# Context and norm products of an attention stage as products of 32 columns of the array

## What was changed

A context product of 64 columns becomes two of 32 columns with the same moving operand, so four lie side by side. The same is done to the norm products. The norm items `n` leave the stream of projections; each runs behind `context(t)` of a fixed step, after its sums: those of a pair behind steps 10, 12, 14 and 15 (in the last two pairs that are prepared, 10, 12, 15 and 16). Each still takes the bank that the next long item wants. `m` moves by one product. The helper `place` and the other items are as before.

```diff
+    TAIL = {}
+
+    def put_tail(s, t):
+        TAIL[t] = new_item(*s)
+        ENDS[t].append(TAIL[t])
+
-    def fill(base, seq, inside, steps):
+    def fill(base, seq, inside, steps, behind):
+        at = [base]
+
+        def reach(t):
+            while at[0] < t:
+                if at[0] - base in behind:
+                    put_tail(behind[at[0] - base], at[0])
+                at[0] += 1
 
         tot = sum(NMM[i[0]] * COST[i[0]] for i in list(seq) + list(inside.values()))
         k = 0
         for s in seq:
+            reach(base + k * steps // tot)
             item = new_item(*s)
             for m in range(NMM[s[0]]):
+                reach(base + k * steps // tot)
                 place(item, m, base + k * steps // tot)
...
+        reach(base + steps)
...
-        inside = {(("k", P, 2), 10): ("n", P, 0), (("k", P, 3), 10): ("n", P, 1)}
+        behind = {10: ("n", P, 0), 12: ("n", P, 1)}
         if g < NSG:
-            inside[(("v", g, vt), 26)] = ("n", P, 2)
-            inside[(("v", g, vt + 1), 22)] = ("n", P, 3)
-            inside[(("v", g, vt + 2), 26)] = ("m", P, 0)
-            fill(p * SPP, qk + [("v", g, vt + j) for j in range(VT // 2)], inside, SPP)
+            behind[14], behind[15] = ("n", P, 2), ("n", P, 3)
+            inside = {(("v", g, vt + 2), 27): ("m", P, 0)}
+            fill(p * SPP, qk + [("v", g, vt + j) for j in range(VT // 2)], inside, SPP, behind)
         else:
-            fill(p * SPP, qk, inside, 13)
-            for b, t in ((2, 15), (3, 16)):
-                short = new_item("n", P, b)
-                place(short, 0, p * SPP + t)
-                place(short, 1, p * SPP + t)
+            fill(p * SPP, qk, {}, 13, behind)
+            put_tail(("n", P, 2), p * SPP + 15)
+            put_tail(("n", P, 3), p * SPP + 16)
...
                 elif kind == "n":
-                    ins = e.matmul(ps[m * 64:m * 64 + 64, :], bones, sq[m][:, (b % 2) * 512:(b % 2) * 512 + 512],
-                                   start=True, stop=True)
+                    for h in range(2):
+                        r = m * 64 + h * 32
+                        ins = e.matmul(ps[r:r + 32, :], bones[:, h * 32:h * 32 + 32],
+                                       sq[m][:, (b % 2) * 512:(b % 2) * 512 + 512], start=True, stop=True)
...
                 for h in range(2):
-                    c = (kt * 2 + pl) * 128 + h * 64
-                    e.matmul(psc[h * 64:h * 64 + 64, off:512], V[g % 2][:, c:c + 64],
-                             expb[t % 2][:, h * 1024 + at:h * 1024 + at + 512 - off],
-                             start=(kt == 0), stop=(kt == 4 * qb + 3))
+                    for i in range(2):
+                        r = h * 64 + i * 32
+                        c = (kt * 2 + pl) * 128 + r
+                        e.matmul(psc[r:r + 32, off:512], V[g % 2][:, c:c + 32],
+                                 expb[t % 2][:, h * 1024 + at:h * 1024 + at + 512 - off],
+                                 start=(kt == 0), stop=(kt == 4 * qb + 3))
...
             context(t)
+            if t in TAIL:
+                run_item(TAIL[t], 0, NMM["n"])
```

## The program it belongs to

```python
xn = _layernorm(x)                                   # x: (8, 2048, 2048)
q = rope((xn @ wq_w.T + wq_b).reshape(B, L, 32, 64))
k = rope((xn @ wk_w.T + wk_b).reshape(B, L, 32, 64))
v = (xn @ wv_w.T + wv_b).reshape(B, L, 32, 64)
scores = einsum('bnqh,bnkh->bnqk', q, k) / 8         # causal mask
attn = softmax(scores)
s = einsum('bnqk,bnkh->bnqh', attn, v).reshape(B, L, 2048) @ wo_w.T + wo_b
x1, x2 = xn @ quantize(w1).T, xn @ quantize(w2).T    # hidden 5632
g = silu((sigmoid(x1) * x2) @ quantize(w3).T)
out = x + s * g
```

## The kernel as it stood

| | before |
|---|---|
| median of 3 runs | 3375.58 us (3374.69 to 3515.91) |
| the profiled execution's own time | 3372.55 us |
| its span, slowest core | 3370.7 us |
| spans of the 8 cores | 3347.4 to 3370.7 us |
| PE busy | 3238.1 us (96%) |
| DVE, ACT, POOL busy | 1504.7, 904.2, 239.1 us |
| L804 context products | 1280, 184.6 us busy |
| attention stage, 300 to 1240 us: PE busy | 902.96 of 940.00 us |
| the same stretch: DVE, ACT busy | 473.75, 575.51 us |
| granted TensorE clock there | 0.99 |

### One profiled run, no edit

One profiled execution on the slowest core, in us unless ns is written; L12 is line 12 of the kernel. 1 busy time (PEld: TensorE's weight loads), 2 busy tenths in 40 slices (PEclk: granted clock), 3 DMA queues, 4 the chain that ended last, 5 costly groups with the idle time before them and its releaser, 6 DMA issues.

```text
span 3370.7 us, 50733 instructions; the slowest of 8 cores (3347.4 to 3370.7 us)
## 1 busy us (share of the span) xinstructions
PE 3238.1 (96%) x18550; PEld 1456.4 (43%) x18852; DVE 1504.7 (45%) x1816; ACT 904.2 (27%) x1189; POOL 239.1 (7%) x277
## 2 busy tenths in 40 slices
PE   4899999999999978999999999999999999999999
PEld 3434444444444422444444444444444444444444
DVE  6445455555554542224555555455555545451111
ACT  3356665566666554000000000000000000000000
POOL 1111111111111110000000000000000001110000
PEclk9789999999999997999999999999999999999999
DMA  8466657656565672324554445344444447674443
GB/s 220 100 154 160 161 152 166 169 158 159 156 163 150 170 195 69 75 56 175 175 173 169 169 169 170 128 132 137 132 134 134 137 135 231 226 222 148 146 149 120
DMA packets 260787, 517.82 MB, mean 154 GB/s; under 512 B 120512, under 2 KB 154944, under 8 KB 239552
## 3 DMA queue, kind: packets, MB, share of 16 engines
q1 hardware_dynamic: 128160, 391.32, 36.3%
q0 software_dynamic: 25488, 58.21, 9.5%
q10 hardware_dynamic: 106896, 65.03, 6.8%
HBM read 459.91 MB, written 56.10 MB: 153 GB/s over the span
## 4 chain that ended last, share of the span: by engine, by line
PE 87%; DMA 4%; issue 3%; DVE 2%; ACT 2%; SPq 1%; POOL 1%; DVEq 0%; ACTq 0%; POOLq 0%
PE px L850 36%; PE po L870 17%; PE ring L729 12%; PE ring L751 6%; PE sc L782 4%; PE ring L734 4%; PE psc L804 4%; PE psc L813 2%; DMA gch<-w 2%; DMA bvb<-bv 1%; ACT expb L634 1%; SPq L417 1%; POOL sq L1166 1%; DMA qs<-qe 1%; PE po L881 1%
## 5 line engine op out<-in xcount | busy, mean ns | idle before, releaser
L850 PE MATMUL px<-XNT,wb 128*128 128x512 bf16 x5519 | 1210.1, 379 | 7.2 <-DVE small L1117 1.2
L850 PEld LDWEIGHTS px<-XNT,wb 128*128 128x128 bf16 x5632 | 551.0, 98 | 665.7 <-issue 1.7
L634 ACT ACTIVATE expb<-sc,small 128x1024 bf16<-128x1024 f32 (+2 forms) x640 | 595.7, 982 | 433.6 <-PE sc L782 416.3
L729 PE MATMUL ring<-XNT,Wqk 128*128 128x512 bf16 x1939 | 483.9, 390 | 14.7 <-issue 7.9
L659 ACT ACTIVATE sgb<-px 128x512 f32<-128x512 f32 x176 | 105.1, 597 | 1307.7 <-PE px L850 1307.7
L1103 DVE TENSOR_TENSOR hidb<-sgb,px 128x512 bf16<-128x512 f32 x176 | 121.0, 688 | 569.2 <-PE px L850 569.0
L870 PE MATMUL po<-w3a,hch 128*128 128x512 bf16 x1380 | 304.3, 380 | 5.3 <-DVE w3a L1012 3.8
L729 PEld LDWEIGHTS ring<-XNT,Wqk 128*128 128x128 bf16 x2048 | 185.0, 99 | 281.9 <-issue 120.0
L870 PE MATMUL po<-w3b,hch 128*128 128x512 bf16 x1293 | 283.6, 379 | 1.4
L734 PE MATMUL ring<-Wv,XNT 128*128 128x256 bf16 x2048 | 263.5, 279 | 19.4 <-DVE small L928 7.5
L734 PEld LDWEIGHTS ring<-Wv,XNT 128*128 128x128 bf16 x2048 | 194.4, 100 | 93.0 <-issue 67.7
(11 more groups left out here) (74 smaller groups left out, 1734.1 us busy)
## 6 DMA issues: line engine op xcount, KB each, us to landing
gch<-w SPq DMA_DIRECT2D x176, 512.0 KB, 5.0
stg<-w SPq DMA_DIRECT2D x88, 1024.0 KB, 7.3
g<-w SPq DMA_DIRECT2D x44, 1024.0 KB, 6.3
hch<-hid_sc SPq DMA_DIRECT2D x64, 704.0 KB, 5.1
hid_sc<-hidb ACTq DMA_DIRECT2D x176, 128.0 KB, 3.6
w3s<-w SPq DMA_DIRECT2D x88, 256.0 KB, 4.0
w3s<-w POOLq DMA_DIRECT2D x88, 256.0 KB, 5.5
xs<-x SPq DMA_DIRECT2D x16, 1024.0 KB, 15.2
```

What stands on the lines that cost most here:

```text
L634: e.activation(expb[t % 2][:, h * 1024:h * 1024 + w], sc[h][:, 0:w], AF.Exp, bias=negm[p % 2][:, h:h + 1], scale=0.125).then_inc(a_ex, 1)
L729: ins = e.matmul(ps[:, :], Wqk[a % 2][:, c:c + 128], XNT[:, (b * DT + m) * 512:(b * DT + m) * 512 + 512], start=first, stop=last)
L850: ins = e.matmul(pp[u % 4][:, :], wb[i % 4][:, dt * 128:(dt + 1) * 128], XNT[:, (lb * DT + dt) * 512:(lb * DT + dt) * 512 + 512], start=(d ...
```

## A guess before measuring

TensorE was taken to set the pace in attention, busy 902.96 of 940.00 us. Savings of 38 us (tile shape) and 13 us (norms) made about 51 us off 3375.6; predicted 3326 us, range 3311 to 3362.

## Timing with the edit

Change in run time: -0.89%.

| | before | after |
|---|---|---|
| median | 3375.27 us | 3345.19 us |
| ratio of the times, 95% interval | 1 | 0.9911 (0.9888 to 0.9933) |
| the profiled execution's own time | 3372.55 us | 3344.67 us |
| its span, slowest core | 3370.7 us | 3342.9 us |
| spans of the 8 cores | 3347.4 to 3370.7 us | 3317.0 to 3342.9 us |

The change takes 30 us off, 0.9%, clear of the measurement. The last row needs a word, as the rest of the text goes by it. From the start of the first scores product of each step one reads how the 320 steps follow each other. Pairs 1 to 12 (of 0 to 15) are 240 steps without the start and the end of the stage; their time is given as the mean of the 8 cores of one profiled execution (the cores took 878.0 to 883.0 us before and 854.0 to 866.1 us after), while whole executions of one kernel differ by some 20 us.

The account below looks back on a forecast made before the run.

Parts of the forecast that it names:

- Changing the tile's shape between context and sums: Attention steps: each change of tile shape costs about 0.12 us; removing one in each of 320 steps saves 38 us.
- four products of 32 columns run side by side: Context products: the passes stay two of 512 columns, now with four products side by side.
- The doubled weight loads hide: Context products: twice the weight loads should hide, as those of the sums do, adding no time.
- The feared other side: Context: four weights don't run in one pass or loads show; 0.2 us or more a step, 3425 us; chance of slower 0.05.
- A norm behind the sums costs 0.22 us less: Norms moved out of the stream: no slower product and no extra cut there; 60 x 0.22 = 13 us saved.
- The waits change by plus or minus 3 us: Waits around norms, 8 us before: some go, but norms near the preceding item's eviction may wait for VectorE; plus or minus 3.
- only the time from group to group counts: Attention stage: TensorE busy 902.96 of 940.00 us and waits small, so the time between starts of matmul groups counts.

## Review

### Why the prediction was right or wrong

The forecast was 3326 us with a range of 3311 to 3362, about 51 us off the time; measured were 3345.19 us, 30 us off. Direction and range held, the size was 1.7 times too large (the sum of 51 us gives 3324.6 us, not 3326).

- **Changing the tile's shape between context and sums costs about 0.12 us a step, 38 us in all, and four products of 32 columns run side by side: right.** From the start of the context to the start of the sums it took 0.44 instead of 0.55 us, in short steps 0.18 instead of 0.29, so the price is 0.11 us whatever the length of the products. With the context part alone 240 steps took 24.0 us less, which makes 32 us for all 320. The Trainium skill, "TensorEngine Tiling (Array Packing)", section "Tiling Modes", says that a change of the tiling mode drains TensorE; the 0.11 us that went with the change of shape agree.
- **The doubled weight loads hide: right.** Two passes of 0.215 us are 0.43, and the eight products with their loads took 0.44 us. The feared other side, in which each step pays 0.2 us, did not come.
- **A norm behind the sums costs 0.22 us less, 13 us in all: right for the products, and not in the time.** A norm adds 0.21 us in the trace, one pass. But the norms' part alone took only 4.2 us off 240 steps, where 48 norms are worth 10.6.
- **The waits change by plus or minus 3 us: this is the step that failed.** It looked at the waits next to the norms, which indeed shrank (the wait for the eviction before a norm is 1.6 us). It didn't follow what else a norm releases, and took from the small waits of the old kernel that only the time from group to group counts. The context's wait for the causal mask went from 2.3 us to 18.3 us in the profiles of the slowest cores, and nearly all the lost time lies where the last step but one of a pair has its context.

The main cause of the smaller gain: in even pairs the mask of step 18 comes too late, and PE begins that step's context 2.3 us later than it could, since the chain of work that ends in this mask starts 1.9 us later against the steps, the steps are shorter, and the chain runs through a burst of weight loads. The chain is norm, square of `q`, rotation, gamma sum, gamma load, spread of the sums, swap of `k`, rotation, mask. Before the change the mask ended 1.1 us before the context began (21.79 and 22.91 us after the scores of step 14, means over six even pairs and 8 cores). The change did two things to it. Its start, the second norm, moved by 1.86 us against the steps (from -1.79 to 0.07), and the steps behind got shorter, so that the scores of step 19 came 0.97 us sooner. The mask now ended at 23.62, while PE would have been ready at 21.85. The burst, six or seven loads mostly of 256 KB in even pairs and four in odd ones, was there before as well: the swap landed 6.2 us after its last issue had ended, in both kernels.

With the whole change and only the weight loads held back until that rotation, the swap landed 2.0 us after its last issue had ended, the last stretch of even pairs, from the scores of step 19 to those of the next pair, took 4.04 instead of 6.52 us, and 240 steps took 836.6 us instead of 859.9. The same hold-back in the kernel before gave 877.7 instead of 880.0 us. So between two kernels without the collision the change is worth 41.1 us in 240 steps, as much as its products promise, and with the collision 20.1 us. Putting the second norm alone back into the stream, which undid 1.30 of its 1.86 us, got back 7.9 of the 23.3 us. With the context part alone, where the burst is in full and all norms are in their old places, that last stretch took 4.37 us. So neither the burst nor shorter steps alone bring the wait: it takes the norms' new places and the burst together.

Of these 23.3 us, 6 x (6.52 - 4.04) = 14.9 lie in the last stretch of even pairs, 6 x (4.39 - 3.97) = 2.5 in that of odd ones, 5 x (3.92 - 3.12) = 4.0 in the first stretch behind an even pair and 1.3 in that of pair 1, behind pair 0. These first stretches go with TensorE's clock. With the change each core was granted half speed (1.2 instead of 2.4 GHz) for 12.4 us of these pairs on average, nearly all of it from the wait at a pair's end into the next pair; with the loads held back for 0.9 us, before for 0.0 us. That the wait brings it is read from the places; it wasn't tested apart.

What stays open: how the gain of the late loads divides between the quicker issue of the spread (5.09 us on one core instead of 6.89) and the quicker landing of the swap. By the means the swap's last issue ended 0.9 us sooner and the swap landed 5.1 us sooner; the rotation could use 3.6 us of that, as VectorE wasn't free before.

### What to carry to other kernels

Groups of matmuls with unlike tile shapes cost about 0.11 us at each border, so give neighbours one shape, even with twice the instructions, and put short products where a border already stands. When an item moves, list everything that its end releases and follow it through the in-order queues to the next point where two engines meet; compare there how much slack the old kernel had, since "no wait" can mean 1 us to spare. Large prefetches that nobody needs soon are best issued when no short transfer on the critical chain is in flight.

### What the runs showed of the hardware

Four products of 512 columns with four different weights stream side by side at the rate of one: 0.44 us for eight. Seven loads of 256 KB on GpSimd's queue stretch four transfers of 64 KB inside SBUF on SyncE's queue from 2.0 to 6.2 us, from the end of the last issue to the landing (means over six pairs and 8 cores).

The clock at the start of a run makes cores differ by a third of what this change is worth. In the first 240 us cores are granted either some 0.94 or some 0.84 of full speed on average, in one and the same execution. Windows of cores 0 and 2 before the change, with the clock third from the right:

```profile
0.00:240.00 240.00, 179.30 (x1347) 98.26 (x1351) 123.46 (x203) 100.26 (x135) 35.26 (x44) 0.94 0.68 166
0.00:240.00 240.00, 185.40 (x1265) 98.78 (x1277) 119.62 (x198) 92.98 (x125) 32.41 (x41) 0.84 0.66 162
```

Core 2 began pair 1 10.0 us after core 0 (227.2 and 217.2 us) and ended 12.2 us after it (3370.7 and 3358.5 us). Executions of one kernel fell into such groups too (the change with the loads held back: 3305.0 to 3327.5 us), which is why the comparisons above go by steps in the middle of the stage.
